# Ternary feed-forward weights: signs and magnitudes written by ACT, one DVE operation for each piece

**Trace summary.** The page is one execution under the profiler, slowest core; times in us unless marked ns, Lnnn a source line. Parts: engine busy times, 40 slices in busy tenths (PEclk is TensorE's granted clock), DMA queues, the critical chain, the costliest instruction groups (busy, mean ns, idle before and its releaser), DMA issues.

```text
span 348.0 us, 9342 instructions
## 1 busy us (share of the span) xinstructions
PE 284.1 (82%) x3808; PEld 210.0 (60%) x3808; DVE 260.3 (75%) x516; ACT 210.0 (60%) x362; POOL 117.1 (34%) x133
## 2 busy tenths in 40 slices
PE   8686464657788888989798979998898989876786
PEld 8565353446447665767566846775586658644545
DVE  3568476949789697978797879787978787778472
ACT  5155836044489647973797379656965696456080
POOL 3735886143254334342434343131312111111100
PEclk9878786888899999999999999999999999999999
DMA  7594995728366759367846595347334612350501
GB/s 271 74 345 96 168 158 107 116 46 131 75 116 69 139 122 161 63 122 145 160 62 122 93 162 83 56 84 152 65 53 92 143 35 40 68 107 2 121 2 61
DMA packets 55434, 37.29 MB, mean 107 GB/s; under 512 B 35808, under 2 KB 48352, under 8 KB 55136
## 3 DMA queue, kind: packets, MB, share of 16 engines
q1 hardware_dynamic: 45312, 23.23, 29.3%
q0 software_dynamic: 9216, 12.59, 25.0%
q10 hardware_dynamic: 864, 0.88, 0.8%
HBM read 16.23 MB, written 4.19 MB: 59 GB/s over the span
## 4 chain that ended last, share of the span: by engine, by line
PE 35%; DVE 32%; ACT 20%; issue 10%; DMA 1%; SPq 0%; POOL 0%; DVEq 0%; ACTq 0%; POOLq 0%
PE ps L863 35%; ACT k_x L739 6%; ACT act L765 4%; DVE row_max L436 3%; DVE shifted L440 3%; DVE ctx_n L455 3%; DVE ctx_t L463 3%; DVE w L552 2%; DVE prob_t L446 2%; ACT q_t L725 2%; ACT prob L718 2%; DVE y L561 2%; DVE hid L404 2%; DVE row_inv L451 2%; DVE stats L410 2%
## 5 line engine op out<-in xcount | busy, mean ns | idle before, releaser
L863 PE MATMUL ps<-t,w 128*128 128x256 bf16 x512 | 62.4, 273 | 11.9 <-DVE w L552 11.8
L863 PE MATMUL ps<-n_t,t 128*128 128x512 f16 x256 | 60.0, 383 | 5.2 <-DVE hid L404 2.3
L863 PEld LDWEIGHTS ps<-t,w 128*128 128x128 f16 x512 | 48.1, 98 | 24.1 <-DVE w L552 17.0
L739 ACT ACTIVATE k_x<-ps,cols_sb,k_down 128x256 f32<-128x256 f32 x124 | 59.1, 573 | 3.0 <-PE ps L863 3.0
L296 POOL DMA_INDIRECT hid<-in_table,idx_sb x32 | 51.7, 1616 | 18.6 <-DMA hid<-in_rows 10.0
L765 ACT ACTIVATE act<-ps,cols_sb 128x512 f32<-128x512 f32 x64 | 41.7, 710 | 18.2 <-PE ps L863 18.1
L552 DVE TENSOR_TENSOR w<-act,w 128x512 f16<-128x512 f32 x64 | 42.8, 682 | 2.6 <-ACT w L773 1.5
L863 PEld LDWEIGHTS ps<-n_t,t 128*128 128x128 bf16 x256 | 24.3, 98 | 33.4 <-issue 4.9
L863 PE MATMUL ps<-v_x,prob_t 128*32 128x68 f32 x1024 | 35.2, 305 | 8.0 <-DVE prob_t L446 8.0
L863 PE MATMUL ps<-n_t,w_hi 128*128 128x256 f16 x256 | 39.9, 280 | 1.5 <-DVE n_t L392 1.4
L863 PEld LDWEIGHTS ps<-v_x,prob_t 128*32 128x32 f32 x1024 | 30.6, 131 | 14.1 <-issue 14.1
(11 more groups left out here) (87 smaller groups left out, 497.0 us busy)
## 6 DMA issues: line engine op xcount, KB each, us to landing
hid<-in_rows SPq DMA_DIRECT2D x16, 256.0 KB, 3.8
v_x<-v_sb SPq DMA_DIRECT2D x64, 64.0 KB
hid<-bo_all POOLq DMA_DIRECT2D x16, 256.0 KB, 4.0
hid<-in_rows POOLq DMA_DIRECT2D x16, 256.0 KB, 4.3
out<-y SPq DMA_DIRECT2D x14, 256.0 KB, 2.5
w<-in_w SPq DMA_DIRECT2D x2, 1024.0 KB, 6.7
n_t<-n_parts SPq DMA_TRANSPOSE x60, 3.3
hid<-in_table,idx_sb POOLq DMA_INDIRECT x32, 4.4
```

The costliest lines, as they stand in the source:

```text
L739: last = nc.scalar.activation(k_x[:, c % 2, g, h, :], ps[:, BANK_K, g * CT:(g + 1) * CT], ACT.Identity, bias=cols_sb[:, col:col + 1], scal ...
L863: return nc.tensor.matmul(o, l, r, start=start, stop=stop)
```

**Old kernel.**

- time, median of 3 runs: 349.6 us (348.77 to 349.97)
- the profiled execution: 349.83 us, span 348.0 us
- busy: PE, DVE, ACT, POOL: 284.1, 260.3, 210.0, 117.1 us
- granted clock of PE, mean: 0.951; 0.83 in 60 to 80 us and in 80 to 100 us, 1.00 from 100 us on
- chain that ended last: PE 35%, DVE 32%, ACT 20%, issue 10%
- table loads of ACT: 14 over the kernel, 1,283 ns each; none at the magnitudes

**Reference program.**

```python
def _ternary(w):
    scale = jnp.maximum(jnp.mean(jnp.abs(w)), 1e-08)
    w_t = jnp.clip(jnp.round(w / scale), -1.0, 1.0)
    return w + jax.lax.stop_gradient(w_t - w)
...
h = jnp.einsum('bsd,fd->bsf', x, _ternary(W1)) + b1
h = jax.nn.gelu(h, approximate=False)
out = jnp.einsum('bsf,df->bsd', h, _ternary(W2)) + b2
...
h = _L0_tok_ref(x, L0_tok_W, L0_tok_b)
h = h + _L0_attn_ref(_layernorm(h, axis=-1), ...)
h = h + _L0_ffn_ref(_layernorm(h, axis=-1), ...)
```

**Modification.** ACT's pass over the magnitudes keeps them, in float32, in `sizes` (a view of `act`, which is not used before stage 3), instead of throwing them away in `t12`. Two new ACT passes at the end of ACT's stage 1 write the signs of w1 and w2 into `t12`. DVE then makes each piece as (magnitude > limit) times sign, in place in `t12`, in one operation; the comparison with the negative limit, its tile and its limit go.

```diff
--- before.py
+++ after.py
@@ -90,8 +90,6 @@
         expo = sb("expo", [P, T])
         abs_sum = sb("abs_sum", [P, 2])
         limit = sb("limit", [P, 2])
-        neg_limit = sb("neg_limit", [P, 2])
-        below = sb("below", [P, 2, PIECE], BF16)
         stats1 = sb("stats1", [P, 2, T, 6])
         stats2 = sb("stats2", [P, T, 6])
         mom1 = sb("mom1", [P, 2, T, 2])
@@ -122,6 +120,7 @@
         act = sb("act", [P, FB, BT * P])
         y = sb("y", [P, 2, T, E])
 
+        sizes = act[:].rearrange("p f n -> p (f n)").rearrange("p (w n) -> p w n", w=2)
         act_hi = w12[:, 0].bitcast(F16).rearrange("p (f n) -> p f n", f=FB)
         act_lo = w4[:].rearrange("p w k e -> p (w k e)").bitcast(F16).rearrange("p (f n) -> p f n", f=FB)
 
@@ -148,8 +147,8 @@
             sem(n) for n in ("w_maxima", "w_max_ready", "w_spread_ready", "w_all", "w_pow2_ready", "w_down_ready",
                              "w_up_ready", "o_down_ready", "k_down_ready", "w_hi_ready", "w_lo_ready",
                              "bv_rep_ready", "bvo_done", "bo_ready"))
-        (abs_ready, abs_total, limit_ready, below_ready, tern_ready) = (
-            sem(n) for n in ("abs_ready", "abs_total", "limit_ready", "below_ready", "tern_ready"))
+        (abs_ready, abs_total, limit_ready, sign_ready, tern_ready) = (
+            sem(n) for n in ("abs_ready", "abs_total", "limit_ready", "sign_ready", "tern_ready"))
         (stats1_done, moments1, var1_ready, rstd1_ready, n1_ready, n1hi_ready, n1lo_ready) = (
             sem(n) for n in ("stats1_done", "moments1", "var1_ready", "rstd1_ready", "n1_ready", "n1hi_ready",
                              "n1lo_ready"))
@@ -470,15 +469,13 @@
                 nc.vector.tensor_tensor(ctx_lo[:], ctx_t[:], ctx_hi[:], ALU.subtract).then_inc(ctxlo_ready, 1)
 
             def ternary(j):
+
                 w, at = j * PIECE // (KT * FF), j * PIECE % (KT * FF)
-                part = w12[:, w, at:at + PIECE]
-                if j >= 2:
-                    dve.wait_ge(tern_ready, j - 1)
-                nc.vector.tensor_scalar(below[:, j % 2], part, neg_limit[:, w:w + 1], None, ALU.is_lt)\
-                    .then_inc(below_ready, 1)
-                dve.wait_ge(below_ready, j + 1)
-                nc.vector.scalar_tensor_tensor(t12[:, w, at:at + PIECE], part, limit[:, w:w + 1], below[:, j % 2],
-                                               ALU.is_gt, ALU.subtract).then_inc(tern_ready, 1)
+                part = t12[:, w, at:at + PIECE]
+                if at == 0:
+                    dve.wait_ge(sign_ready, w + 1)
+                nc.vector.scalar_tensor_tensor(part, sizes[:, w, at:at + PIECE], limit[:, w:w + 1], part,
+                                               ALU.is_gt, ALU.mult).then_inc(tern_ready, 1)
 
             def weight_scale():
 
@@ -530,10 +527,8 @@
                 nc.vector.tensor_scalar(limit[:], ps[:, BANK_FF, 0:2], 1.0 / (FF * E), 1e-8, ALU.mult, ALU.max)\
                     .then_inc(limit_ready, 1)
                 dve.wait_ge(limit_ready, 1)
-                nc.vector.tensor_scalar(neg_limit[:], limit[:], -0.5, None, ALU.mult).then_inc(limit_ready, 1)
+                nc.vector.tensor_scalar(limit[:], limit[:], 0.5, None, ALU.mult).then_inc(limit_ready, 1)
                 dve.wait_ge(limit_ready, 2)
-                nc.vector.tensor_scalar(limit[:], limit[:], 0.5, None, ALU.mult).then_inc(limit_ready, 1)
-                dve.wait_ge(limit_ready, 3)
 
             def parts(m, f):
                 n = m * FB + f + 1
@@ -774,8 +769,11 @@
 
             def magnitudes(w):
                 act_e.wait_ge(wff_landed[w], 16)
-                nc.scalar.activation(t12[:, w, :], w12[:, w, :], ACT.Abs, accum_out=abs_sum[:, w:w + 1])\
+                nc.scalar.activation(sizes[:, w, :], w12[:, w, :], ACT.Abs, accum_out=abs_sum[:, w:w + 1])\
                     .then_inc(abs_ready, 1)
+
+            def signs(w):
+                nc.scalar.activation(t12[:, w, :], w12[:, w, :], ACT.Sign).then_inc(sign_ready, 1)
 
             def high_turned1(c):
 
@@ -809,6 +807,9 @@
                     else:
                         high_part2(s - 1)
                     high_part1(s + 3)
+                    if s == 1:
+                        signs(0)
+                        signs(1)
                 elif n is not None:
                     if live(s + 1):
                         queries(s + 1)
```

**Predicted.** VectorE's stream was taken to set the end of stages 1 and 2; savings of 1.4 and 1.9 us sum to -3.3 us, nearly all reaching the end: 346.3 us, range 345.1 to 347.9 us.

**Effect.** New time over old: 0.988, so faster.

| | before | after |
|---|---|---|
| time, median | 349.76 us (348.77 to 349.97, 4 runs) | 345.18 us (344.94 to 346.12, 4 runs) |
| ratio of the times | | 0.988, 95% interval 0.9853 to 0.9906 |
| the profiled execution: time, span | 349.83, 348.0 us | 344.94, 343.1 us |
| busy: PE, DVE, ACT | 284.1, 260.3, 210.0 us | 284.1, 256.2, 213.7 us |

What follows compares the result with a forecast made beforehand.

Steps and rivals of the forecast that it cites:

- VectorE's comparison-and-select pairs set the pace at the end of stages 1 and 2: Second and third chunk stages: VectorE reaches the next row maxima only after four pairs; ScalarE idles 8.5 us, TensorE waits for ScalarE.
- Four pieces take 2.8 us in place of 4.7, at 0.75 us each less 0.05 of overlap: Each of the two stages: one operation replaces each 1.18 us pair, so a stage can save 1.9 us.
- Stage 1 gives 1.4 us, because VectorE waits 0.6 us for the first signs: Second chunk stage: first sign pass, after ScalarE's cast, ends near 62.1 us, VectorE ready at 61.4; row maxima 1.4 us earlier.
- Stage 2 gives 1.9 us: Third chunk stage: removing the comparisons of its four pairs adds the full 1.9 us to the gain.
- TensorE's projections of stage 3 move by only 1.4 us, but they are no longer the last to arrive: TensorE, stage 3: projections come 1.4 us earlier, less than VectorE's gain, yet were claimed not to arrive last.
- Two passes of 1.9 us on ScalarE are free in its 8.5 us of idle time: ScalarE, before the shifted scores: two added sign passes fit its idle time and cost nothing in themselves.
- A table load could take back 1.2 us: ScalarE, ahead of the signs: a 1.28 us table load would take back about 1.2 us, giving 347.5 us.
- The clock, named as the way to a slower kernel, by 4 us of matmuls at the low level, to 350.8 us: TensorE after 84 us: shifted waits keep it at low clock some 4 us more, about 350.8 us; slower given 0.03.

**Why the prediction was right, and which of its terms were short.**

The prediction was 346.3 us, 3.3 us less than the 349.6 us before, within 345.1 to 347.9 us; the kernel takes 345.18 us, 4.6 us less (ratio 0.988, interval 0.9853 to 0.9906). Direction and cause held; the gain was put 1.3 us too low, and the time lies at the low edge of the range. Measured a second time, the changed kernel took 344.84 us, which is 0.3 us below that edge.

The main cause is that VectorE's eight comparisons (one for each piece of 512 columns of the weights, four in stage 1 and four in stage 2), of 0.45 to 0.48 us each and some 0.5 us with their semaphore, are gone from the path that sets the end. With all eight put back, and everything else of the change kept, the kernel takes 349.23 us. With only the first four back it takes 347.38 us, with only the last four 346.77 us, beside 344.84 and 345.18 us for the changed kernel: 1.9 us for the last four and 2.2 to 2.5 us for the first four, together about the 4.1 to 4.4 us that all eight cost. The traces give it more sharply. From the operation on the limits to the row maxima of stage 3, without the stretch in stage 2 where TensorE's clock differs, the way took 19.69 us before, 19.53 with all eight comparisons back, 17.45 with the first four, 17.88 with the last four, and 15.80 us in both traces of the changed kernel. So 3.73 us are the comparisons, 0.16 us are left for the dropped operation on the limits, and the rest of the gain is in the clock and in the scatter of the runs.

- *VectorE's comparison-and-select pairs set the pace at the end of stages 1 and 2.* Right. The row maxima that follow them open the next stage for ScalarE and so for TensorE, and what was gained up to there arrived whole: the row maxima of stage 3 come 4.95 us earlier in the two traces, and the end of the kernel 4.9 us. From those row maxima to the end, the kernel before, the changed one and the three with comparisons back all took 260.2 to 260.6 us.
- *Four pieces take 2.8 us in place of 4.7, at 0.75 us each less 0.05 of overlap.* Right, slightly high: 2.66 and 2.62 us. The rows of before had already the period of overlapping neighbours (a comparison starts 0.67 us after the start of a select of 0.75 us), so 4 times 0.67 could have been read from them.
- *Stage 1 gives 1.4 us, because VectorE waits 0.6 us for the first signs.* The wait is real and is 0.44 us. The step that was mis-sized is the time at which VectorE and ScalarE arrive there: the dropped operation on the limits, 0.2 us, came ahead of the cast that ScalarE has to finish, and the normalisation behind it took 0.74 us in place of 0.86, so that the signs began 1.70 us after the operation on the limits and not 1.95. With both, stage 1 gave 1.8 us up to the row maxima behind it (2.04 for the pieces, less 0.24 from the limits to the first piece).
- *Stage 2 gives 1.9 us.* It gave 2.09.
- *TensorE's projections of stage 3 move by only 1.4 us, but they are no longer the last to arrive.* This was wrong. Before the change TensorE waited 2.27 us for VectorE's residual in front of the first up projection. In both traces of the changed kernel it came there without a wait, 1.0 and 0.15 us after the residual had ended, so its projections are now the last to arrive. That cost at most 0.2 us, since the row maxima of stage 3 came early on VectorE and not through this matmul.
- *Two passes of 1.9 us on ScalarE are free in its 8.5 us of idle time.* Right: 3.40 us of idle time are left in front of the exponentials, and the kernel that keeps the signs and has all eight comparisons back is no slower than the one before (ratio 0.9965, 0.994 to 0.9991).
- *A table load could take back 1.2 us.* It did not come: 14 loads before and 14 after. The Trainium skill, "ScalarE: Activation LUTs", says in its section on table sets that cheap functions (relu, copy, identity, abs) are in every set beside one expensive one. The trace agrees for the magnitudes, which ran between two exponentials without a load; the signs did so as well. The same page's section "What ACT_TABLE_LOAD costs" has the time of an activation with immediate scale and bias as 186 ns and 0.833 ns for each column, from which an estimate is 1,892 ns for 2048 columns; the trace has 1,895 for the signs.
- *The clock, named as the way to a slower kernel, by 4 us of matmuls at the low level, to 350.8 us.* 346.3 us and some 4 us give about 350.3, so that sum was not exact. In the first trace of the changed kernel TensorE did run longer at the low level in stage 3, by 1.1 us up to the up projection, and most of that fell into the former wait of 2.27 us. The sum of the forecast held nothing for the clock, and on the whole it moved the other way, in stage 2. TensorE waits for ScalarE's copies ahead of the last projections of stage 2: 4.57 us before, 2.90 and 2.38 us in two traces of the changed kernel. The way from the row maxima to the reciprocals of that stage, a stretch whose work the change does not touch, took 9.49 us before and 8.70 and 8.19 us after. The kernels with the comparisons of stage 1 in their place (before, all eight back, first four back) waited 4.57, 4.23 and 3.79 us and took 9.49, 9.55 and 8.81 us; those without (changed twice, last four back) waited 2.90, 2.38 and 2.42 us and took 8.70, 8.19 and 8.21 us: 0.9 us between the means. That the waits are shorter is the change's doing, as TensorE's start follows the row maxima by 4.5 us in every trace. That the shorter waits kept the clock up is a correlation over three traces each, with 0.7 us between two traces of kernels that are alike up to there, so it is a likely second part of the gain, of which the size is not settled.

The terms as measured are then 1.8 and 2.1 us for the two stages and 0.8 us for the clock between the trace of before and the first of the changed kernel, and 0.3 us by which the latter is ahead already at the limits, in front of the pieces. Two traces of the changed kernel reach the limits at 57.98 and 58.48 us, the one of before at 58.25, so the 0.3 us is the scatter of the runs and not the change.

The Trainium skill, "TensorE: Matmul & The Clock Gate", says in its Part 1 that "the default state is throttled, and activity releases the throttle". The traces of the kernels told above agree as far as the order goes: after 2.4 us of waiting all 76 matmuls ran at 2.4 GHz, after 2.9 and 3.8 us the first ones still did and later ones fell to 1.2 GHz, and after 4.2 and 4.6 us already the first group ran at 1.2 GHz.

One thing stays open. With five groups of ten more matmuls in TensorE's stages 0 to 2, meant to keep its clock up, the old kernel became slower (351.53 us, ratio 1.0048), where a faster or an equal one had been expected; in its trace the loss of 3.4 us lies in the last 27 us, where the granted clock is low, and no run shows why. From the limits to the row maxima of stage 3 the same trace bears out the account: it is 0.8 us shorter in the stretch of stage 2 where the clock matters, and 0.01 us in all the rest, though TensorE ran the scores of stage 3 faster there.

**What to carry to other kernels.**

Where an engine's stream alone decides when the next stage opens, an operation taken out of it is worth its whole period there: 2.08 us for four comparisons here, in a kernel whose TensorE is 82% busy. Moving work to an engine was free here because it fell in a wait that is longer than the work. Read the period of such operations from the distance of their starts, not from their durations, and follow what comes ahead of the moved work on both engines, since a small operation dropped upstream moves both. A shorter wait of TensorE may pay a second time through its clock, as the traces here suggest: count that as part of the range, as its size differs from run to run. To tell such a part from the rest, measure the way from one fixed operation to another in each trace and take out the stretch in which the clock differs: here what was left agreed to 0.01 us between traces of the same work.

**What the runs showed of the hardware that was not expected.**

In this kernel the clock that TensorE meets after a wait is not fixed by the program alone. Two kernels that are alike up to the contexts of stage 2 (with all eight and with the first four comparisons put back) waited 4.23 and 3.79 us ahead of the same four matmuls, which then took 1.03 and 0.61 us, and the reciprocals behind them came 0.74 us apart. Ten more matmuls shortly ahead of such a wait did not protect those behind it: a wait of 4.48 us was left in the old kernel, and although the first matmuls ran at the high level, the later ones of that stretch fell to the low one (4.19 us for the stretch, against 3.69 us after a wait of 2.68 us).
